# Windowed-attention stack on Trainium2: the two diagonals of the attention band folded and partly moved by SyncE, rotary tables made a tile at a time, and another order of work on every engine

## The edit

Six things are changed in the stack. (1) The fifth column of `band` goes. Instead `diag` holds the first window's block of the tile before, its four heads of a group placed as a diagonal of 32 x 32 blocks, and `v_prev` the last 32 rows of V of the tile before, one head per 32 partitions; so two matmuls over 128 rows replace each eight over 32 rows. Both are filled by SyncE's transfers. (2) Of the four own blocks, ScalarE copies two (`COPIED`) and SyncE moves two. (3) GpSimd makes the rotary tables one tile at a time, behind `scale_probs`, instead of a layer's at once. (4) The bias of the layer norm is projected through the up and gate weights once a layer (`project_bias`, `add_bias`) and added with b1, in place of an addition to every normalised tile. (5) `finish` stands ahead of the K cosines. (6) The order of the other work is changed on all engines.

```diff
-        band = sb("band", [P, 2, P // W + 1, HEADS, W])
+        band = sb("band", [P, 2, P // W, HEADS, W])
+        v_prev = sb("v_prev", [P, 2, 2, 2, HD])
+        diag = sb("diag", [P, 2, 2, 2, PAIRS // 2, W])
+        bias = sb("bias", [P, 2, 2 * FF])
+        ps_bias = ps_q[:, N:N + 2 * FF]
-        MOVED = 16 * (P // W)
+        COPIED = 2
+        MOVED = 16 * (2 * (P // W) - 1 - COPIED)
 # SyncE
-                    for wd in range(P // W):
-                        ...
-                        sp.dma_start(band[keys, par, wd if wd else P // W], probT[rows, par, 0]).then_inc(band_moved[par], 16)
+                    for wd in range(1, P // W):
+                        ...
+                        sp.dma_start(band[keys, par, wd], probT[rows, par, 0]).then_inc(band_moved[par], 16)
+                    for wd in range(COPIED, P // W):
+                        rows = slice(W * wd, W * wd + W)
+                        sp.dma_start(band[rows, par, wd], probT[rows, par, 1]).then_inc(band_moved[par], 16)
+                    if n % TILES:
+                        for g in range(4):
+                            heads = probT[0:W, par, 0].rearrange("k (e r g) q -> k e r g q", e=2, r=2)
+                            sp.dma_start(diag[W * g:W * g + W, par, :, :, g], heads[:, :, :, g]).then_inc(diag_moved[par], 16)
+                def move_values(n):
+                    sp.wait_ge(v_out, 2 * n + 2)
+                    wait(sp, valued, 2 * n)
+                    for g in range(4):
+                        ...
+                        sp.dma_start(v_prev[W * g:W * g + W, n % 2].rearrange("k r e d -> k r (e d)"),
+                                     heads[:, :, g]).then_inc(v_prev_moved[n % 2], 16)
 # TensorE, values
-                        for p, e, rows, h, cols in heads:
-                            mm = pe.matmul(ps_vo[rows, P * p:P * p + W], v_sb[P - W:P, c - 1, cols],
-                                           band[P - W:P, n % 2, P // W, h, :], start=False, stop=True, skip_group_check=True)
+                        for e in range(2):
+                            rows = slice(HD * e, HD * e + HD)
+                            mm = pe.matmul(ps_vo[rows, :].rearrange("d (p q) -> d p q", q=P)[:, :, 0:W], v_prev[:, (n - 1) % 2, r, e, :],
+                                           diag[:, n % 2, e, r], start=False, stop=True, skip_group_check=True)
+                def project_bias(layer):
+                    ...
+                    for k in range(2 * FF):
+                        mm = pe.matmul(ps_bias[:, k:k + 1], st.up[:, layer % 2, k, :], st.vec[:, layer % 2, 1:2],
+                                       start=(k == 0), stop=True, skip_group_check=True)
 # VectorE
-                                             op0=ALU.mult, op1=ALU.mult).then_inc(xn_half, 1)
-                    dve.wait_ge(xn_half, n + 1)
-                    dve.tensor_scalar(xn[:, :], xn[:, :], st.vec[:, lay(n) % 2, 1:2], None, ALU.add).then_inc(xn_done, 1)
+                                             op0=ALU.mult, op1=ALU.mult).then_inc(xn_done, 1)
+                def add_bias(layer):
+                    ...
+                    dve.tensor_tensor(bias[:, layer % 2, :], ps_bias, st.vec[:, layer % 2, 3:], ALU.add).then_inc(bias_done, 1)
 # GpSimd
-                def make_tables(layer):
+                def make_tables(first, count):
                     ...
                         scale_probs(m - 2)
+                        if live(m + 2):
+                            make_tables(m + 2, 1)
-                    if live(m) and m % TILES == TILES - 1 and lay(m) + 1 < DEPTH:
-                        make_tables(lay(m) + 1)
-                make_tables(0)
+                make_tables(0, TILES)
```

More of the change, by code:

```diff
@@ L422, in windowed_attention_stack @@
          flipped, band_own, valued, o_out, wo_done, x1_done, cen_done, cen_sq_done,
-         var_done, var_ln, rstd_done, xn_half, xn_done, gate_done, a_done, gelu_done, hid_done,
-         down_done, x_done) = map(sem, names)
+         var_done, var_ln, rstd_done, xn_done, gate_done, a_done, gelu_done, hid_done,
+         down_done, x_done, bias_proj, bias_done) = map(sem, names)
         ZEROED = 5
         band_moved = [sem(f"band_moved{par}") for par in range(2)]
-        MOVED = 16 * (P // W)
+        COPIED = 2
+        MOVED = 16 * (2 * (P // W) - 1 - COPIED)
+        v_prev_moved = [sem(f"v_prev_moved{par}") for par in range(2)]
+        diag_moved = [sem(f"diag_moved{par}") for par in range(2)]
+        not_first = lambda n: sum(k % TILES != 0 for k in range(n % 2, n + 1, 2))
+        not_last = lambda n: sum(k % TILES != TILES - 1 for k in range(n % 2, n + 1, 2))
         def wait(eng, s, value):
@@ L464, in weights @@
                     if step == 0:
-                        sp.wait_ge(tables, layer - 1)
+                        sp.wait_ge(tables, TILES * (layer - 1))
                         st.load_gain(sp, layer)
@@ L473, in weights @@
                         st.load_o(sp, layer)
-                    if step == 6:
+                    if step == 4:
                         st.load_ff(sp, layer)
@@ L479, in period @@
                         move_bands(m - 2)
+                        if (m - 2) % TILES < TILES - 1:
+                            move_values(m - 2)
                     weights(m // TILES + 1, m % TILES)
@@ L518, in turn @@
                     wait(pe, hid_done, FF * (n - 2))
+                    if x == 0:
+                        wait(pe, bias_done, (n + 2) // TILES)
                     for p in range(PAIRS):
@@ L555, in values @@
                     for p, e, rows, h, cols in heads:
[L556 removed]
+                        mm = pe.matmul(ps_vo[rows, P * p:P * p + P], v_sb[:, c, cols], band[:, n % 2, :, h, :],
                                        start=(p == 0), stop=(c == 0), skip_group_check=True)
                     if c:
[L560 to L562 removed]
+                        if r == 0:
+                            pe.wait_ge(v_prev_moved[(n - 1) % 2], 64 * not_last(n - 1))
+                            pe.wait_ge(diag_moved[n % 2], 64 * not_first(n))
+                        for e in range(2):
+                            rows = slice(HD * e, HD * e + HD)
+                            mm = pe.matmul(ps_vo[rows, :].rearrange("d (p q) -> d p q", q=P)[:, :, 0:W], v_prev[:, (n - 1) % 2, r, e, :],
+                                           diag[:, n % 2, e, r], start=False, stop=True, skip_group_check=True)
                     mm.then_inc(valued, 1)
@@ L591, in up @@
                         mm.then_inc(done, 1)
+                def project_bias(layer):
+                    pe.wait_ge(st.ff_w[layer % 2], 48 * (layer // 2 + 1))
+                    pe.wait_ge(normed, 2 * (TILES * layer + 2) + 1)
+                    for k in range(2 * FF):
+                        mm = pe.matmul(ps_bias[:, k:k + 1], st.up[:, layer % 2, k, :], st.vec[:, layer % 2, 1:2],
+                                       start=(k == 0), stop=True, skip_group_check=True)
+                    mm.then_inc(bias_proj, 1)
                 def down(n):
@@ L602, in period @@
                         project_qk(m, 0)
+                    if tail:
+                        attn_out(m - 3)
                     if scores:
                         turn(m - 1, 1)
+                    if head:
+                        project_v(m, 0)
                     if tail:
-                        attn_out(m - 3)
+                        centred(m - 3)
                     if head:
@@ L609, in period @@
                     if tail:
-                        centred(m - 3)
-                    if head:
-                        project_v(m, 0)
+                        variance(m - 3)
                     if scores:
                         score(m - 1, 0, 2)
-                    if tail:
-                        variance(m - 3)
-                    if scores:
                         score(m - 1, 2, 3)
+                        score(m - 1, 3, PAIRS)
                     if head:
                         project_v(m, 1)
-                    if scores:
-                        score(m - 1, 3, PAIRS)
                     if tail:
                         up(m - 3)
+                    if head and m % TILES == 2:
+                        project_bias(lay(m))
                     if live(m - 2):
@@ L646, in v_copy @@
                     act.wait_ge(v_proj, 2 * n + h + 1)
-                    wait(act, valued, 2 * (n - TILES + 2))
+                    wait(act, valued, 2 * (n - TILES + 1))
+                    if n >= TILES and n % TILES < TILES - 1:
+                        wait(act, v_prev_moved[n % 2], 64 * not_last(n - TILES))
                     act.activation(v_sb[:, n % TILES, N * h:N * h + N], ps_vo[:, :], ACT.Copy).then_inc(v_out, 1)
@@ L695, in rstds @@
                     act.wait_ge(var_done, n + 1)
-                    wait(act, xn_half, n)
+                    wait(act, xn_done, n)
```

(67 more changed lines are left out.)

10 lines of the change are left out of this document (6 added, 4 removed).

## The computation

```python
def local_attention(q, k, v):            # 16 heads of 64, window w = 32, n = 512
    look = lambda t: ...                 # own window's keys, and those of the window before
    mask = (it < jb) | (it > jb + w) | (jb == -1)
    sim = jnp.where(mask, -max, einsum('bhwie,bhwje->bhwij', bq, look(bk)) * QK_SCALE)
    return einsum('bhwij,bhwje->bhwie', softmax(sim), look(bv))
def attn_layer(x, Wqkv, qs, ksc, Wo):
    q, k, v = split(x @ Wqkv, 3, -1)     # per head
    q, k = l2norm(q) * qs, l2norm(k) * ksc
    q = q * cos * scale + rotate_half(q) * sin * scale
    k = k * cos / scale + rotate_half(k) * sin / scale
    return local_attention(q, k, v) @ Wo
def ffn_layer(x, g, bln, W1, b1, W2, b2):
    xn = (x - mu) / sqrt(var + 1e-05) * g + bln
    a, gate = split(xn @ W1 + b1, 2, -1)
    return a * gelu(gate) @ W2 + b2
for i in range(DEPTH):
    x = attn_layer(shift_tokens(x), ...) + x
    x = ffn_layer(shift_tokens(x), ...) + x
```

## Baseline

| | before |
|---|---|
| time, median of 3 runs | 619.66 us (618.94 to 622.82) |
| the profiled execution's own time | 619.35 us |
| its span, slowest core | 617.6 us (cores 614.2 to 617.6) |
| granted TensorE clock, mean by core | 0.891 to 0.900 |

### One profiled run, no edit

The page is one execution under the profiler, slowest core; times in us unless marked ns, Lnnn a source line. Parts: engine busy times, 40 slices in busy tenths (PEclk is TensorE's granted clock), DMA queues, the critical chain, the costliest instruction groups (busy, mean ns, idle before and its releaser), DMA issues. The chain is left out here.

```text
span 617.6 us, 16122 instructions; the slowest of 8 cores (614.2 to 617.6 us)
## 1 busy us (share of the span) xinstructions
PE 514.4 (83%) x6588; PEld 351.4 (57%) x6588; DVE 453.0 (73%) x686; ACT 422.4 (68%) x743; POOL 364.1 (59%) x220
## 2 busy tenths in 40 slices
PE   4455779999998999899998999989998684678855
PEld 3123447567675766676675676666667573344433
DVE  3544777788889888788987888888887515378843
ACT  3243468788887888788886888878886634267753
POOL 0056886766697766777677667777666101476400
PEclk9776799999999999999999999999998966666677
DMA  3910000211013121022211211100200003000010
GB/s 96 313 64 1 2 18 20 85 53 30 7 48 97 54 58 47 16 86 55 58 53 52 65 42 48 53 19 20 58 18 14 23 2 94 4 1 1 1 40 8
DMA packets 15482, 28.11 MB, mean 46 GB/s; under 512 B 4272, under 2 KB 8368, under 8 KB 14640
## 3 DMA queue, kind: packets, MB, share of 16 engines
q1 hardware_dynamic: 15408, 27.08, 15.3%
HBM read 20.64 MB, written 0.13 MB: 34 GB/s over the span
## 5 line engine op out<-in xcount | busy, mean ns | idle before, releaser
L894 POOL TENSOR_TENSOR wa_qks<-wa_qkn,wa_tab_s 128x512 f32<-128x512 f32 x96 | 147.9, 1562 | 87.8 <-DVE wa_qkn L768 87.8
L900 POOL TENSOR_TENSOR wa_qkc<-wa_qkc,wa_qks 128x1024 f32<-128x1024 f32 x48 | 113.0, 2355 | 28.3 <-DVE wa_qkc L777 24.4
L762 DVE TENSOR_REDUCE wa_ssq<-wa_sq 128x16 f32<-128x1024 f32 x48 | 58.3, 1215 | 45.9 <-ACT wa_sq L643 45.9
L673 ACT ACTIVATE wa_band<-wa_probT 32x512 f32<-32x512 f32 x96 | 60.2, 628 | 27.7 <-DVE wa_probT L804 25.9
L777 DVE TENSOR_TENSOR wa_qkc<-wa_qkn,wa_tab_c 128x1024 f32<-128x1024 f32 x48 | 73.5, 1531 | 0.9
L500 PE MATMUL wa_ps_q<-st_qkv,XS 128*128 128x512 f32 x96 | 52.9, 677 | 8.0 <-DVE XS L838 3.2
L556 PE MATMUL wa_ps_vo<-wa_band,wa_v_sb 128*64 128x128 f32 x768 | 54.3, 285 | 0.4 <-ACT wa_band L673 0.4
L904 POOL TENSOR_TENSOR wa_prob<-wa_prob,wa_srec 128x1024 f32<-128x1024 f32 x24 | 45.7, 1906 | 13.2 <-DVE wa_srec L797 13.2
L511 PE MATMUL wa_ps_vo<-st_qkv,XS 128*128 128x512 f32 x96 | 51.6, 619 | 2.2 <-ACT wa_v_sb L648 2.2
L570 PE MATMUL wa_ps_t<-wa_o_sb,st_o 128*128 128x128 f32 x384 | 49.9, 286 | 1.4 <-ACT wa_o_sb L679 1.4
L643 ACT ACTIVATE wa_sq<-wa_ps_q 128x1024 f32<-128x1024 f32 x24 | 24.6, 1026 | 38.2 <-PE wa_ps_q L500 38.2
(11 more groups left out here) (189 smaller groups left out, 1114.0 us busy)
## 6 DMA issues: line engine op xcount, KB each, us to landing
st_qkv<-in_w_qkv SPq DMA_DIRECT2D x6, 1024.0 KB, 5.6
wa_band<-wa_probT SPq DMA_DIRECT2D x96, 64.0 KB, 2.0
st_qkv<-in_w_qkv SPq DMA_DIRECT2D x6, 512.0 KB, 4.5
st_o<-in_w_o SPq DMA_DIRECT2D x6, 512.0 KB, 4.5
st_up<-in_w_up SPq DMA_DIRECT2D x6, 384.0 KB, 3.5
st_down<-in_w_down SPq DMA_DIRECT2D x6, 192.0 KB, 3.2
st_gain<-in_qk_gain SPq DMA_DIRECT2D x6, 128.0 KB, 3.7
X<-in_x SPq DMA_DIRECT2D x4, 64.0 KB, 2.8
```

Of the source, the lines that this page charges most:

```text
L673: act.activation(band[rows, n % 2, wd], probT[rows, n % 2, 1], ACT.Copy).then_inc(band_own, 1)
L762: dve.tensor_reduce(ssq[:, x, :], sq[:, x], AX.X, ALU.add).then_inc(ssq_done, 1)
L894: last = pool.tensor_tensor(qks[:, x, :, to], qkn[:, x, :, src], table, ALU.mult)
L900: pool.tensor_tensor(qkc[:, x], qkc[:, x], qks[:, x], ALU.add).then_inc(rotated, 1)
```

## A guess before measuring

The prediction took the kernel as bound by a loop across engines in the 27-period windowed stack. From 619.7 us it took 9.5 for the tables and 15 for the shorter period, giving about 595 us, range 585 to 611.

## Timing with the edit

Run time went down by 0.63%.

The changed kernel takes 617.63 us (median of 20 runs, 612.53 to 627.93) and the kernel before, in its 20 runs, 622.33 us. The ratio is 0.9937 with a 95% interval of 0.9909 to 0.9964: faster by 0.6%. The forecast was 595 us, range 585 to 611. The profiled execution took 612.53 us with a span of 610.8 us on its slowest core, and it was the fastest of the 20, so its trace shows the change at its best.

What follows compares the result with a forecast made beforehand.

Steps and rivals of the forecast that it cites:

- The tables made a tile at a time take away 9.5 us: In the period making the next layer's tables the flip comes 1.9 us late, five times; tile-wise making removes 9.5 us.
- The update of XS ahead of the K cosines frees VectorE, the chain through GpSimd closes at 17.1 us, and 15 us come from it: VectorE's 1.9 us wait before the squares' reduction can go; the loop closes in about 17.1 us, about 15 us over 24.
- The bias once a layer lies off the path: In the windowed stack, handling the layer norm's bias once a layer lies off the path; no time is given for it.
- The folded diagonal keeps TensorE at 16.8 us of work: Folding takes out most of L561's 0.65 us twice a tile, keeping TensorE below the loop, at about 16.8 us.
- The nine transfers have some 5 us until the values need them: The nine transfers of each tile have some 5 us before the values need them; no cost is given.
- The way to lose: the flip waits for GpSimd, and late transfers hold the values: Late flip delays Q normalisation 2 us, transfers hold values: period grows 0.8 us, 629 us; slower by over 1%: 0.07.

## Looking back

### Why the prediction missed

**The main cause.** The changed kernel's transfers hold TensorE: it waits 9.1 to 15.2 us a core for those of the diagonal. Behind the flip (the transpose of the probabilities) SyncE issues nine transfers one after the other, 0.6 us each. The values need the last of them 7.5 us after the flip's end in the median, 7.3 at the earliest. A landing is counted from the start of its issue, so with 0.65 us from one issue's start to the next the last of nine lands at 8 x 0.65 + 1.9 = 7.1 us when nothing is late. But in 136 of 144 such tiles on the eight cores at least one issue took more than 0.8 us, and the last transfer landed 7.8 us after the flip's end in the median. In TensorE's nine longest stands (1.95 to 2.76 us) the last landing itself took 3.2 to 4.1 us. With the four transfers for the diagonal left out, and the waits for them, the kernel took 596.5 us instead of 617.0: 20.5 us. The mean period, 17.74 us against 17.22, accounts for 12.5 us of that over 24 tiles. Some 4 us lie behind the last flip (from it to the end 128.9 us by the mean of the cores, against 125.0), and another 4 us are the difference in how far the slowest core stands above the mean of the eight (7.0 us changed, 2.8 us without these transfers).

So the parts come to this: tables by the tile alone gave 613.4 us, the rest of the change without the diagonal's transfers a further 17 us, and those transfers took 20.5 us back.

The prediction, step by step:

- *The tables made a tile at a time take away 9.5 us.* Right in mechanism, and the size is within what was measured: the kernel before with this alone took 613.4 us, ratio 0.987, and its periods of 19.6 us became 17.7.
- *The update of XS ahead of the K cosines frees VectorE, the chain through GpSimd closes at 17.1 us, and 15 us come from it.* Nearly right for the new order as a whole, if the transfers for the diagonal are away: 17.07 to 17.09 us in quiet periods, 17.22 us in the mean. (0.6 us over 24 tiles is 14 us, not 15.) Half of the chain is the predicted one: XS, K cosines, GpSimd's rotation and scaling, and the flip, which waits 0.23 us for it. The other half is a neighbour. In a quiet period GpSimd's rotation of Q ended 0.37 us before the turn that needs it, where a turn held by the rotation alone starts 0.10 us behind it; what came last was ScalarE's copy of V, for which the values waited 0.50 us. That this other way is so nearly as long as the predicted one is luck. Nor is the update of XS enough by itself: in the old order of TensorE that move, on top of the tile-wise tables, made the period 18.60 instead of 17.68 us, since TensorE stood 1.60 us for the rotated K.
- *The bias once a layer lies off the path.* Wrong, with a small price. Its 12 matmuls take 1.40 us of TensorE, which has no slack left. They fall in the period that has no diagonal part, which should be the shortest of the four and is 17.21 us on half of the cores and 17.5 us in most layers on the others, against 17.07 to 17.09; TensorE is idle for only 0.13 us of it. What it would be without them was not tried; they can cost at most 1.4 us a layer.
- *The folded diagonal keeps TensorE at 16.8 us of work.* Right for three periods of four: the second part of the values fell from 0.65 us to 0.44 and 0.39, and TensorE is busy 16.4 to 16.7 us of a quiet period, where before it was up to 17.5. In the period with the bias it is busy 17.1 us and more. And the gain was bought with the four transfers. The new order with the old fifth column and its small matmuls, which needs one transfer in place of these four, was not run.
- *The nine transfers have some 5 us until the values need them.* This is the step that failed: the wait for the transfers was put at nothing, with no sum of issues against it. They had 7.5 us in the median and needed 7.8. In the trace of the kernel before, four issues took 2.4 us and a landing 2.0, so the last of nine could have been read there as 8 x 0.6 + 2.0 = 6.8 us at best, and single issues of up to 1.8 us stood there too. The distance from the flip's end to the second part of the values was 8.3 us before and had to shrink with the period; with four transfers the last had landed 3.5 us ahead of it.
- *The way to lose: the flip waits for GpSimd, and late transfers hold the values.* Half of it came: the flip waits 0.2 to 0.5 us at most places, and the transfers do hold the values. It was given as one far case at 629 us. Its second half came, and took 20.5 us.

Is it the issue or the data? Both. With the same four transfers carrying one row instead of 32 the kernel took 603.9 us: 13.0 of the 20.5 us go away with the data, though the median issue still takes 0.6 us. What the data changes is how often an issue is held up: 56 of 144 tiles had one of more than 0.8 us, in place of 136, and the ninth issue began 5.1 us after the flip's end in place of 5.9. With the diagonal's transfers issued first, TensorE waited 34 to 38 us a core for the own and previous windows' blocks instead, and the kernel took 651.8 us. Whether it is the bytes or the number of small pieces that holds an issue up stays open, as both fell together. In both kernels with fewer or smaller transfers some operands are zero in place of data. The matmuls that read them take 0.42 and 0.39 us, against 0.44 and 0.39 in the changed kernel, and the granted clock is 1.0 in the periods compared.

Moving two own blocks from ScalarE to SyncE is close to a trade: with ScalarE copying all four the kernel took 615.3 us, TensorE waited 1.2 us a core at most for the diagonal, and 20.4 to 20.9 us a core for ScalarE's copy of V behind the extra block copy. Only that placement of the two copies was tried.

The Trainium skill, "DMA: Bandwidth & Descriptors", section "Issuing engines are not separate DMA queues", says that issuing from several engines saves only the sequencer's time, usually small beside the DMA itself. Here one issue takes 0.6 us beside a landing of 1.9 us, and nine in a row 5.5 us, so in this kernel that time is not small. Issuing a part of the nine from another engine was not tried.

### What to carry to other kernels

Count the issues in front of a transfer, not only its landing: the last of n transfers behind one event is there at n - 1 issues plus one landing at the earliest, with room left for an issue that takes 1 us longer, and that sum has to be set against the moment of need in the new, shorter period. When the slack is taken out of a loop, each transfer that comes late costs its wait, after the longest waits the clock too, and the worst of eight cores. Test the parts of a bundle alone: here one part alone did at least as well as the whole, one alone made the kernel slower, and one cost more (20.5 us) than the rest of the new order gave (17 us).

### What the runs showed of the hardware that was not expected

- One issue on SyncE takes 0.59 us with 32 rows of 2 KB, 0.61 with 128 pieces of 128 bytes and 0.59 with four such pieces: the median hardly depends on what is moved. Single issues took up to 2.0 us. With the 128 pieces in the row 136 of 144 tiles had an issue of more than 0.8 us, with the four pieces 56. The longest periods came on several cores at the same tile.
- The four longest stands of TensorE for the diagonal (2.32 to 2.76 us) were followed by a granted clock of 1.2 GHz for some time: the transposes behind one took 1.83 us instead of 1.09. Those periods lasted 20.8 to 21.5 us, while five with stands of 1.95 to 2.26 us lasted 19.1 to 19.4 us at full clock. The Trainium skill, "TensorE: Matmul & The Clock Gate", section "Part 1: The HAM clock gate (the "warmup" mystery)", has the two levels, 1.2 and 2.4 GHz, and calls the lower one the default that activity releases; the trace agrees with the two levels (1.83 against 1.09 us).
- A loop closed by on-chip engines alone repeats to 0.03 us on all cores and in all periods (17.68, 18.60). A loop with transfers just at the margin spreads by 1 us and more, and in the 17 runs its slowest core was 7.0 us above the mean of the eight.
